# Weights and context laid out contracted index first by the host; softmax shares spread back to rows as two f16 halves

## The edit

`kernel()` lays every input out on the host with a new function: each weight with the contracted index on the partitions, the context twice (turned and as it was, side by side in one array), x with rows first, positions and norm rows already spread over the partitions. The kernel loads these as they are used. The transposes of weights and context, on the DMA queue and on TensorE, go, and so do the buffers and semaphores of them. Context f16 halves are written straight into `ctx_t`. In the spread the f32 matmul of the shares becomes two f16 matmuls each, of the high half and the rest of the shares lifted by 2^16, with one more small VectorE operation per batch. The three projections of the second attention read their weights from the new layouts.

```diff
-    def __init__(self, core, name, dram, k):
+    def __init__(self, core, name, dram, outs, ins, k):
         self.name, self.dram, self.k = name, dram, k
-        self.outs, self.ins = dram.shape
-        self.blocks, self.chunks = -(-self.outs // P), -(-self.ins // P)
-        self.t = core.sb("t_" + name, [P, self.chunks, self.blocks * P], F16)
-        self.colsum = core.sb("cs_" + name, [P, self.outs], F16)
+        self.outs, self.ins, self.chunks = outs, ins, -(-ins // P)
+        self.size = self.chunks * outs
+        self.t = core.sb("t_" + name, [P, self.chunks, outs], F16)
+        self.colsum = core.sb("cs_" + name, [P, outs], F16)
...
-    wq, wk, wv, wo = attention
-    q_norm, k_norm, pos_ctx, pos_x, inv_freq = tables
+    wq, wkv, wo = attention
+    positions_in, rows_in = tables
...
-    c.wq_t = c.sb("wq_t", [P, KV_HEADS, 2, 2, SHARE * HEAD_DIM], F16)
-    c.wkv_t = c.sb("wkv_t", [P, 2, 2, 2, KV_HEADS, HEAD_DIM], F16)
-    c.wo_t = c.sb("wo_t", [P, 2, 2, 2, HEADS // 2, P], F16)
+    c.wq_t = c.sb("wq_t", [P, 2, 2, HEADS * HEAD_DIM], F16)
+    c.wkv_t = c.sb("wkv_t", [P, 2, 2, KV_HEADS, 2, HEAD_DIM], F16)
+    c.wo_t = c.sb("wo_t", [P, 2, HEADS, D], F16)
...
-    yc = c.local("yc_a", [P, 4, 2, D])
+    yc = c.local("yc_a", [P, 4, 3, D])
...
-    share_t = c.local("share_t_a", [2 * N_HEADS, P])
-    places = c.local("places_a", [2 * N_HEADS, 4, P])
+    share_t = c.local("share_t_a", [2 * N_HEADS, 2, P], F16)
+    places = c.local("places_a", [2 * N_HEADS, 4, P], F16)
...
-        def turn_ternary(m):
-            eng.wait_ge(W["quant"], m.k + 1)
-            if m.ins % P:
-                eng.wait_ge(W["q_pad"], 1)
-            n = m.chunks * m.blocks
-            eng.dma_start_transpose(m.t[:, :, :].rearrange("p k (b n) -> p (k b) n", n=P),
-                                    split[:, m.k % 2, 0:n * P]).then_inc(w_turned[m.k % 2], 16)
...
-            dram, _, kind = PARTS[n]
-            to = part_raw(n)
-            if kind == "wo":
-                eng.dma_start(to, dram).then_inc(part_loaded[n % 4], 16)
-            else:
-                eng.dma_start(to.rearrange("p (b n) -> p b n", n=D), dram.rearrange("(b p) n -> p b n", p=P))\
-                   .then_inc(part_loaded[n % 4], 16)
-        def turn_part(n):
-            j = len(M) + n
-            eng.wait_ge(W["part_low"], n + 1)
-            eng.dma_start_transpose(PARTS[n][1].rearrange("p (t n) -> p t n", n=P), split[:, j % 2, :])\
-               .then_inc(w_turned[j % 2], 16)
+            eng.dma_start(part_raw(n), PARTS[n][0]).then_inc(part_loaded[n % 4], 16)
...
-            high, low = split_halves(n)[:, 0, :], split_halves(n)[:, 1, :]
-            to, of, less = as_split(n, low), as_turned(n, part_raw(n)), as_split(n, high)
-            for k in range(2):
-                cut = slice(512 * k, 512 * k + 512) if PARTS[n][2] == "wo" else k
-                last = eng.scalar_tensor_tensor(to[:, cut], of[:, cut], W_SCALE, less[:, cut], ALU.mult, ALU.subtract)
-            last.then_inc(W["part_low"], 1)
+            eng.scalar_tensor_tensor(PARTS[n][2](1), part_rows(n), W_SCALE, PARTS[n][2](0), ALU.mult, ALU.subtract)\
+               .then_inc(W["part_low"], 1)
...
-            if m.k >= 2:
-                weights_turned(eng, m.k - 2)
-            k = m.ins // P
-            last = eng.activation(turned(m)[:, 0:k, :, :],
-                                  raw_rows(m)[:, :, 0:k * P].rearrange("p b (k n) -> p k b n", n=P), ACT.Copy,
-                                  bias=-ROUND)
-            if m.ins % P:
-                last = eng.activation(turned(m)[:, k, :, 0:m.ins % P], raw_rows(m)[:, :, k * P:], ACT.Copy, bias=-ROUND)
-            last.then_inc(W["quant"], 1)
+            eng.activation(m.t[:, :, :].rearrange("p k n -> p (k n)"), raw_rows(m), ACT.Copy, bias=-ROUND)\
+               .then_inc(W["quant"], 1)
...
-            weights_turned(eng, j - 2)
-            eng.activation(as_split(n, split_halves(n)[:, 0, :]), as_turned(n, part_raw(n)), ACT.Copy, scale=W_SCALE)\
-               .then_inc(W["part_high"], 1)
+            eng.activation(PARTS[n][2](0), part_rows(n), ACT.Copy, scale=W_SCALE).then_inc(W["part_high"], 1)
...
-        load_ctx = lambda b: eng.dma_start(yc[:, b % 4, 0, :], ctx_in[b, :, :]).then_inc(ctx_loaded[b % 4], 16)
-        load_x = lambda g: eng.dma_start(c.x_rows[:, 4 * g:4 * g + 4, :],
-                                         x_in[4 * g:4 * g + 4, :, :].rearrange("b p n -> p b n"))\
+        load_ctx = lambda b: eng.dma_start(yc[:, b % 4, 0:2, :].rearrange("p a n -> p (a n)"), ctx_in[b, :, :])\
+                                .then_inc(ctx_loaded[b % 4], 16)
+        load_x = lambda g: eng.dma_start(c.x_rows[:, 4 * g:4 * g + 4, :], x_in[:, 4 * g:4 * g + 4, :])\
...
-            b = batch(s, CTX_TURN)
-            if b is not None:
-                eng.wait_ge(S["ctx_low"], b + 1)
-                eng.dma_start_transpose(c.ctx_t[:, b, :, :].rearrange("p s (k r) -> p (s k) r", r=P),
-                                        ctx_hl[:, b % 2, :, :].rearrange("p s n -> p (s n)"))\
-                   .then_inc(ctx_turned[b % 2], 16)
...
-                wait(eng, ctx_turned[b % 2], 16 * (b // 2))
-                eng.tensor_copy(ctx_hl[:, b % 2, 0, :], yc[:, b % 4, 0, :]).then_inc(S["ctx_high"], 1)
+                eng.tensor_copy(c.ctx_t[:, b, 0, :], yc[:, b % 4, 0, :]).then_inc(S["ctx_high"], 1)
...
-                eng.wait_ge(S["vt"], b + 1)
+                eng.wait_ge(ctx_loaded[b % 4], 16 * (b // 4 + 1))
...
-                eng.tensor_copy(to, VT_BANK[:, 0:D].rearrange("p (h s d) -> p h s d", s=2, d=HD))\
+                eng.tensor_copy(to, yc[:, b % 4, 0, :].rearrange("p (h s d) -> p h s d", s=2, d=HD))\
...
-                eng.tensor_copy(share_t[:, :], SHARE_BANK[0:2 * N_HEADS, 0:P]).then_inc(S["share_rows"], 1)
+                flipped = SHARE_BANK[0:2 * N_HEADS, 0:P]
+                eng.tensor_scalar(share_t[:, 0, :], flipped, SHARE_LIFT, None, ALU.mult).then_inc(S["share_rows"], 1)
+                eng.wait_ge(S["share_rows"], 2 * b + 1)
+                eng.scalar_tensor_tensor(share_t[:, 1, :], flipped, SHARE_LIFT, share_t[:, 0, :], ALU.mult,
+                                         ALU.subtract).then_inc(S["share_rows"], 1)
...
-                eng.tensor_tensor(ratio[:, :, :].rearrange("p a n -> p (a n)"), kept[:, :], SHARE_BANK, ALU.mult)\
+                eng.scalar_tensor_tensor(ratio[:, :, :].rearrange("p a n -> p (a n)"), kept[:, :], 1.0 / SHARE_LIFT,
+                                         SHARE_BANK, ALU.mult, ALU.mult)\
...
-        eng.wait_ge(T["posf"], 1)
-        eng.transpose(LEN_BANK[:, 0:2 * BATCHES], pos_f[:, :], c.ident[0:2 * BATCHES, 0:2 * BATCHES])\
-           .then_inc(T["post"], 1)
-        eng.wait_ge(t_loaded["rows"], 48)
-        eng.matmul(SHARE_BANK[:, 0:2 * HEAD_DIM + HALF], c.ones[0:1, :], rows[:, :], start=True, stop=True)\
-           .then_inc(T["rows"], 1)
...
-                eng.wait_ge(ctx_loaded[b % 4], 16 * (b // 4 + 1))
-                wait(eng, S["v_kept"], b)
-                wait(eng, W["mean"], vt_bank["mean"])
-                wait(eng, W["colsum"], vt_bank["colsum"])
-                for k in range(2):
-                    t = eng.transpose(VT_BANK[:, P * k:P * k + P], yc[:, b % 4, 0, P * k:P * k + P], c.ident[:, :])
-                t.then_inc(S["vt"], 1)
-                vt_bank["v_kept"] = b + 1
...
-                    t = eng.matmul(SHARE_BANK[:, P * n:P * n + P], places[:, n, :], share_t[:, :], start=True, stop=True)
+                    for part in range(2):
+                        t = eng.matmul(SHARE_BANK[:, P * n:P * n + P], places[:, n, :], share_t[:, part, :],
+                                       start=(part == 0), stop=(part == 1))
...
-            weights_turned(eng, m.k)
-            wait(eng, S["v_kept"], vt_bank["v_kept"])
-            wait(eng, W["mean"], vt_bank["mean"])
+            eng.wait_ge(W["quant"], m.k + 1)
...
-                                        c.wq_t[:, g, w, k, :],
+                                        c.wq_t[:, w, k, SHARE * P * g:SHARE * P * g + SHARE * P],
...
-                            mm = eng.matmul(kv_view[:, row, :, :], x_t,
-                                            c.wkv_t[:, :, w, k, g, :],
+                            mm = eng.matmul(KV_BANK[:, KEYS * row:KEYS * row + KEYS], x_t,
+                                            c.wkv_t[:, w, k, g, :, :].rearrange("p a d -> p (a d)"),
...
-                        mm = eng.matmul(O_BANK.rearrange("p (r n) -> p r n", r=2), a_t[:, u % 2, a, P * h:P * h + P],
-                                        c.wo_t[:, :, g // 2, w, SHARE * (g % 2) + h, :],
+                        mm = eng.matmul(O_BANK, a_t[:, u % 2, a, P * h:P * h + P], c.wo_t[:, w, SHARE * g + h, :],
...
+def laid_out(inputs):
+    import numpy as np
+    def contraction_first(w, n):
+        outs, ins = w.shape
+        padded = np.zeros((n * P, outs), w.dtype)
```

(113 more changed lines are left out.)

63 lines of the change are left out of this document (17 added, 46 removed).

## The program it belongs to

```python
# x: [16, 128, 256] f32, ctx_2048 of the same shape
x = x + L0_xattn(layernorm(x), ctx, ctx)       # 8 heads of 16 channels; per batch and head:
#     q, k normalised to length 1 over the channels, softmax(5 * q.k), times v
x = x + L0_ffn(layernorm(x), w1, w2)           # ternary weights: round(w / mean|w|) clipped to -1..1, times mean|w|
x = x + L1_xattn(layernorm(x), ctx, Wq, Wk, Wv, Wo, q_norm, k_norm, positions)  # 16 heads of 128, 4 key heads, rope
x = x + L1_ffn(layernorm(x), w1, w2, w3)       # ternary, silu(x w1) * (x w2) through w3
```

## Baseline

| | us |
|---|---|
| median of 3 executions | 823.03 (822.3 to 829.13) |
| the profiled execution, its own time | 828.35 |
| its span in the profile | 826.6 |
| TensorE busy in the span | 688.4 (83%) |
| VectorE busy | 665.1 (80%) |
| ScalarE busy | 625.5 (76%) |
| GpSimd busy | 518.7 (63%) |

### Profiler output for the unedited kernel

The page is one execution under the profiler, slowest core; times in us unless marked ns, Lnnn a source line. Parts: engine busy times, 40 slices in busy tenths (PEclk is TensorE's granted clock), DMA queues, the critical chain, the costliest instruction groups (busy, mean ns, idle before and its releaser), DMA issues. The chain is left out here.

```text
span 826.6 us, 16483 instructions
## 1 busy us (share of the span) xinstructions
PE 688.4 (83%) x4695; PEld 407.1 (49%) x4695; DVE 665.1 (80%) x1666; ACT 625.5 (76%) x2104; POOL 518.7 (63%) x706
## 2 busy tenths in 40 slices
PE   2688898784676568999999999999999999965776
PEld 0234433232233245666666666666666666642342
DVE  3887756434897268999999999999999999957996
ACT  1477876543896168999999999999999999954541
POOL 2667654212565387788878887888788878602553
PEclk9999987555998689999999999999999999998996
DMA  8589889980255045977888868776978788750345
GB/s 236 127 183 175 191 181 245 223 185 4 48 97 97 18 91 113 158 140 127 136 160 134 145 123 156 141 140 126 152 141 142 129 148 142 137 93 15 66 103 124
DMA packets 352848, 109.31 MB, mean 132 GB/s; under 512 B 323668, under 2 KB 351734, under 8 KB 352758
## 3 DMA queue, kind: packets, MB, share of 16 engines
q1 hardware_dynamic: 352758, 108.27, 69.3%
HBM read 20.01 MB, written 8.39 MB: 34 GB/s over the span
## 5 line engine op out<-in xcount | busy, mean ns | idle before, releaser
L1345 ACT ACTIVATE psum<-psum,arena 128x256 f32<-128x256 f32 x256 | 136.1, 532 | 22.1 <-DVE arena L1461 22.0
L1417 DVE SCALAR_TENSOR_TENSOR arena<-psum,arena 128x256 f16<-128x256 f32 x256 | 110.9, 474 | 0.5 <-ACT arena L1362 0.5
L1362 ACT ACTIVATE arena<-psum,arena 128x256 f16<-128x256 f32 x256 | 100.5, 475 | 4.0 <-DVE arena L1430 1.2
L1507 PE MATMUL psum<-wq_t,arena 128*128 128x512 f16 x384 | 94.8, 383 | 9.0 <-DMA arena<-arena 6.7
L1299 POOL TENSOR_TENSOR arena<-arena 128x512 f32<-128x512 f32 x64 | 81.4, 1271 | 31.2 <-DVE arena L1436 31.1
L1539 PE MATMUL psum<-arena 128*128 128x512 f16 x384 | 93.1, 378 | 7.1 <-DVE arena L1444 5.2
L1529 PE MATMUL psum<-arena 128*128 128x256 f16 x768 | 96.1, 276 | 1.1 <-DMA arena<-arena 1.0
L1551 PE MATMUL psum<-wo_t,arena 128*128 128x256 f16 x768 | 94.3, 273 | 0.1
L1551 PEld LDWEIGHTS psum<-wo_t,arena 128*128 128x128 f16 x768 | 75.0, 98 | 22.7 <-DVE arena L1444 0.4
L918 ACT ACTIVATE arena<-psum 128x1024 f32<-128x1024 f32 x64 | 65.4, 1025 | 25.5 <-PE psum L1081 25.4
L1330 POOL TENSOR_TENSOR arena<-arena 128x512 f16<-128x512 f32 x64 | 69.8, 1090 | 22.3 <-DVE arena L1461 22.2
(11 more groups left out here) (174 smaller groups left out, 1651.6 us busy)
## 6 DMA issues: line engine op xcount, KB each, us to landing
split_scratch<-arena SPq DMA_DIRECT2D x48, 128.0 KB, 3.0
arena<-split_scratch SPq DMA_DIRECT2D x32, 192.0 KB, 4.5
arena<-arena SPq DMA_TRANSPOSE x272, 3.4
x_rows<-in_x SPq DMA_DIRECT2D x4, 512.0 KB, 9.9
arena<-in_ctx SPq DMA_DIRECT2D x16, 128.0 KB, 2.8
arena<-in_L_ffn_w SPq DMA_DIRECT2D x2, 1024.0 KB, 9.1
arena<-in_L_xattn_Wq SPq DMA_DIRECT2D x4, 512.0 KB, 6.4
arena<-in_L_xattn_Wo SPq DMA_DIRECT2D x4, 512.0 KB, 5.1
```

What stands on the lines that cost most here:

```text
L1345: last = eng.activation(s_banks(u)[:, h, :], s_banks(u)[:, h, :], ACT.Exp, bias=bias[:, u % 2, h:h + 1], scale=r_q(u)[:, h:h + 1], accum_o ...
L1362: hi = eng.activation(p_hl[:, u % 2, 0, h, :], s_banks(u)[:, h, :], ACT.Copy, scale=share[:, u % 2, h:h + 1])
L1417: last = eng.scalar_tensor_tensor(p_hl[:, u % 2, 1, h, :], s_banks(u)[:, h, :], share[:, u % 2, h:h + 1], p_hl[:, u % 2, 0, h, :], ALU.mul ...
L1507: mm = eng.matmul(Q_BANK, y_t[:, b % 2, x, k, :], c.wq_t[:, g, w, k, :], start=(n == 0), stop=(n == 5))
```

## Forecast, written ahead of the run

TensorE was taken to bound the score matmuls at full and half clock. 48 units at 1.8 us and 16 at 2.6 made 128 us against 160, 32 us less, plus about 1 us from the start: 790 us, range 770 to 811.

## Measured

| | before, us | after, us |
|---|---|---|
| median | 822.66 (820.21 to 829.13, 4 runs) | 793.43 (787.31 to 793.86, 4 runs) |
| profiled execution, its own time | 828.35 | 793.7 |
| its span | 826.6 | 791.7 |

The account below looks back on a forecast made before the run.

Parts of the forecast that it names:

- the sum: First to last score matmul: 48 units at 1.8 us, 16 at 2.6 us, 128 us against 160, 32 us less.
- lighter TensorE work: Opening: f16 spread and no f32 context transposes on TensorE, about 1.4 us less per batch, 0.35 us per unit.
- fewer units at half clock: Score matmuls: 16 of 64 units at 2.6 us after; before, about 65 of 160 us at half clock, 3.3 us each.
- stores and gathers would no longer queue behind the transposes: Opening: every DMA transpose goes, so stores and gathers no longer wait behind them; no separate size given.
- the stretch at half clock should shrink: Score matmuls: about 65 of 160 us at half clock before, forecast to shrink once the opening's DMA transposes go.
- TensorE bounds both: Score matmuls at full and half clock: TensorE, busy 9.63 and 9.73 of 10 us, sets the time per unit.
- the 1.8 forecast: Score matmuls at full clock: TensorE near 1.6 us per unit, ScalarE 1.65, with imperfect overlap 1.8 us.
- The 9 us for the f16 spread: Spread: two f16 matmuls replace one f32, 9 us against 23.2, estimated from f16 score matmuls at 98 ns for 256 columns.
- about 1 us more: Start of the kernel: fewer small loads make it shorter, saving about 1 us more.
- The strongest way to a slower kernel: Score matmuls: sparser TensorE gets half clock throughout, 64 units take 166 us, kernel about 829 us; slower by over 1%: 0.02.

## Looking back

### Why the prediction was right, and where a step of it missed

The prediction was 790 us, from 770 to 811; the kernel took 793.4 us against 822.7 before. That the size came out so near is in part luck. Of the 32 us that the sum took off the time from first to last score, about 28 stood on lighter TensorE work (48 units by 0.35 us, 16 by 0.7) and about 4 on fewer units at half clock. The runs showed nearly the reverse, and the two errors cancelled.

The main cause is the DMA transposes that are gone. Put back on unused data, together with ScalarE's waits for them (it waits for the transpose two back before it splits the next part of a weight), they cost the changed kernel 22.5 us; with the TensorE work of before also back, they cost 28.0. The TensorE work alone moved the median by nothing, and beside the transposes by 4.8 us. The last four columns are from one trace each, from the first to the last score matmul:

| kernel | median, us | first to last score, us | TensorE busy | TensorE idle | granted clock |
|---|---|---|---|---|---|
| before | 822.7 | 155.3 | 133.6 | 21.7 | 0.80 |
| changed | 793.4 | 134.2 | 113.6 | 20.7 | 0.87 |
| changed, f32 spread and context transposes back on TensorE | 792.7 | 132.2 | 118.2 | 14.0 | 0.92 |
| changed, 31 DMA transposes and ScalarE's waits back | 815.9 | 157.6 | 123.5 | 34.1 | 0.78 |
| changed, all of these back | 820.7 | 155.2 | 132.6 | 22.6 | 0.80 |

The ten DMA transposes of the attention weights filled the 16 DMA engines while the attention's stores and gathers needed them: their share from 100 to 160 us was 0.95 with those ten put back, 0.57 without. With those ten the changed kernel took 806.6 us (13.2 us more), with all 31 of the opening 811.0 us (17.6 us more), before ScalarE waited for any. They cost the same, 12.9 us, when stores and gathers were issued from GpSimd's queue, so their data costs that, and not the order of one queue.

The traffic costs twice, by waits and by the clock. With the same TensorE work, transposes and waits raised TensorE's idle time from 14.0 to 22.6 us and its busy time from 118.2 to 132.6, because the clock was lower and the same matmuls took longer. With the lighter work both rose too (20.7 to 34.1, 113.6 to 123.5). In the kernel before, only 8.6 us of TensorE's idle time before the scores ended with a gather, and 7.5 in the changed one: between these two the whole 21 us are busy time, part of it less work and part a higher clock. What share of the clock's fall follows from the waits is not shown.

The prediction did say that stores and gathers would no longer queue behind the transposes and that the stretch at half clock should shrink. That was right in kind. In the sum it stood only as 16 units at half clock where about 20 had passed (65 us at 3.3 us each), worth about 4 us, where the runs put 22.5 to 28.0 us on the transposes and the waits for them.

**"TensorE bounds both."** This is the step that failed. The prediction took TensorE, busy 9.6 and 9.7 of 10 us in two stretches, as the bound at full and at half clock, and counted 0.35 us less per unit from the lighter spread and the missing context transposes. The two stretches were among the busiest. The neighbours of the second, in the kernel before (TensorE's busy time is the number behind 10.00, the granted clock the third from the end):

```profile
140.00:150.00 10.00, 6.06 (x59) 3.08 (x56) 5.31 (x10) 6.79 (x9) 3.87 (x6) 0.84 1.11 235
...
160.00:170.00 10.00, 7.61 (x53) 2.99 (x53) 4.12 (x7) 5.21 (x6) 1.74 (x3) 0.50 1.14 226
```

With the TensorE work put back and no DMA transposes the kernel took 792.7 us: nothing by the median, and some 3 to 4 us where executions at an equal clock are compared (787.3 us at 0.960 against 791.3 at 0.958, 793.7 at 0.942 against 799.3 at 0.939). From 60 to 100 us, nearly at full clock, 20 units passed where 19 had before, 2.0 us each and not the 1.8 forecast. Several engines wait for one another in each unit, and most of what is taken from one becomes idle time of it. Together with the DMA transposes and ScalarE's waits, that work cost about 5 us (820.7 against 815.9), with 22.6 us of TensorE idle against 34.1 without it.

The 9 us for the f16 spread don't follow from the row that the prediction names, either: 98 ns for 256 columns make 49 ns for 128 and 6.3 us for 128 matmuls. It took 10.7. That error is small beside the step above.

**The half clock.** The prediction had about 65 us at half clock before and forecast 16 units at 2.6 us, about 42 us, after. From the mean granted clock between first and last score (0.80 and 0.87) it was about 62 us before and 35 after, an estimate. So the length of the stretch at half clock came out near the forecast. With transposes back the clock between first and last score was lower in each trace: with the ten of the attention weights alone it was 0.83, which makes about 50 us at half clock. The Trainium skill, TensorE: Matmul & The Clock Gate, Part 1, says that the clock follows how busy the engine has been lately. In this trace a high busy share did not bring the full clock: from 150 to 160 us TensorE was busy 9.73 of 10 us at the 1.2 GHz level, in both kernels.

**The sum of the score stretch.** The prediction took 160 us from first to last score before; the trace has 155.3. It forecast 128 us, and 134.2 were measured: 21 us less and not 32. The time from there to the last use of a share fell from 9.5 to 5.5 us, which the prediction hadn't named.

**The start, "about 1 us more".** It was 5 us: the first score matmul starts at 27.1 us instead of 32.1. Before, TensorE's first work was a transpose of the positions, and it stood in order behind VectorE, which cast them only after it had waited for the second load of x. The kernel before:

```profile
14.66 0.18 DVE L956 CAST arena<-arena 32x128 f32<-32x128 int32 x1
...
14.99 0.28 PE L1064 MATMUL psum<-ident,arena 32*128 32x32 f32 x1 [14.99 <-DVE arena L956]
```

Its first lengths matmul follows at 16.9 us. The changed kernel, where that matmul needs no positions:

```profile
9.02 2.04 PE L996 MATMUL psum<-arena,same_head 128*128 128x512 f32 x2 [9.02 <-ACT arena L837]
```

With the TensorE work, the DMA transposes and ScalarE's waits put back, and this start kept, the kernel took 820.7 us against 822.3 (interval of the ratio 0.9952 to 1.0009), so what the start is worth by itself is open between 0 and 4 us.

**ScalarE's waits** were overlooked: in the kernel before it waited 20.7 us for transposes before it could split weight parts. Adding these waits to the 31 transposes cost 4.9 us (815.9 against 811.0), with intervals that overlap. TensorE's waits for gathers before the scores fell by them from 42.7 to 14.7 us; that the gathers catch up while ScalarE waits is a reading of this, and not tested by itself.

**The strongest way to a slower kernel,** half clock in every unit and 829 us, didn't come: the mean clock from 60 to 100 us was 0.95, and from first to last score 0.87.

### What to carry to other kernels

Look at the neighbours of a busy stretch before an engine counts as a bound: at 84 to 91% busy (the kernel before, 60 to 160 us) with short idle gaps behind other engines, 21 us less of TensorE work (23.2 + 8.9 - 10.7) gave 0 to 5 us, and a run with only that work put back is what settles it. Where the granted clock differs from execution to execution, compare executions at an equal clock before a difference counts as nothing. Read the DMA share and the queue's own timeline of a stretch beside the engines' busy times; here, where the share was at 1 and the queue had no gap, traffic that nobody read (the transposes of spare data) delayed the transfers that TensorE waited for. A layout that the host can give, even as a second copy of the data, is worth having where the DMA engines serve something that others wait for.

### What the runs showed of the hardware

- The issue of one DMA transpose of 512 KB (128 x 2048 f16) held the queue 1.9 to 6.1 us: 1.9 and 2.0 us for the first two of that size among the 31, 3.1 to 5.4 for those of the attention weights, and 2.1 to 6.1 where stores and gathers had left that queue. With these ten put back in the changed kernel they add, from 100 to 175 us, 36 us of the 16 engines' time (a share of 0.94 against 0.46, times 75 us), 3.6 us each, or about 146 GB/s, an estimate from these shares. The stores around them, 128 KB each, landed in 3.9 us in place of 2.2, and the gathers in 6.0 in place of 4.4 (the last number of a line). From 110 to 160 us, changed kernel:

```profile
split_scratch<-arena SPq DMA_DIRECT2D x15, 128.0 KB, 2.2
arena<-split_scratch SPq DMA_DIRECT2D x10, 192.0 KB, 4.4
```

and with the ten transposes:

```profile
split_scratch<-arena SPq DMA_DIRECT2D x15, 128.0 KB, 3.9
arena<-split_scratch SPq DMA_DIRECT2D x8, 192.0 KB, 6.0
```

- The Trainium skill, Advanced Engine Details and Errata, section X-Bar Transpose (TRN2), says that transposing DMAs are as fast as regular ones. Against a plain copy of the same 512 KB in 256-byte pieces the runs agree within their intervals (ten copies cost the kernel 10.0 us, ten transposes 13.2, landing in 5.9 us and 6.5). The 350 to 400 GB/s that this section of the Trainium skill expects did not show beside other traffic, where the estimate above is 146; no run has a transpose alone.
- The issue of a plain 512 KB load took 2.9 to 5.3 us in five of six cases when a copy in 2,048 pieces of 256 bytes stood just before it in the queue (1.1 us in the first), about 0.58 us just behind a DMA transpose, whose own issue had been the long one, and 0.45 us in the changed kernel. So such copies held the queue too, at the issue behind them.
- The f32 spread of one batch took 2.07 us at half clock (eight records), the f16 spread in two halves 1.03 us.
- A wait and the clock together: with the ten transposes back, four score matmuls took 0.39 us before an idle stretch of 4.8 us and 0.61 us behind it, and the clock then stayed at half for 30 us, to the last score.
